# Softmax sums of a 16-head attention: from VectorE reductions to products with ones

### What is the reference?

```python
q = (x @ Wq + bq).reshape(B, N, NUM_HEADS, HEAD_DIM)
k = (y @ Wk + bk).reshape(B, M, NUM_HEADS, HEAD_DIM)
v = (y @ Wv + bv).reshape(B, M, NUM_HEADS, HEAD_DIM)
scale = 1.0 / np.sqrt(HEAD_DIM)
scores = jnp.einsum('bnhd,bmhd->bhnm', q, k) * scale
attn = jax.nn.softmax(scores, axis=-1)
out = jnp.einsum('bhnm,bmhd->bnhd', attn, v).reshape(B, N, IMAGE_DIM)
h = jax.nn.relu(out @ W1 + b1)
return h @ W2 + b2
```

### What does the change do?

The sums leave VectorE's reductions. After the four products of a batch with the values, TensorE makes four more of the same turned probabilities with a block `head_ones` (128x32), whose results lie in the same bank beside those of the values: each output feature has the sum of its own head beside it. GpSimd no longer scales the probabilities, and TensorE's turn waits for the exponential in place of the scaling. The heads are picked in every unit, values and sums together (128x256), into a buffer of two slots; VectorE then takes the reciprocal of the picked sums (128x128) and multiplies (128x128) into `oT`. The values of a unit now wait for that of the unit two before it.

```diff
@@ -185,7 +185,9 @@
             p1_own[:, 0:UW], p1_own[:, UW:2 * UW], spare[:, 0:UW], spare[:, UW:2 * UW],
             stage[:, 0:UW], wt_raw[:].rearrange("p k f -> p (k f)")[:, 0:UW])]
         pT1 = xc[:].rearrange("p (n g) q -> p n g q", g=G1)
-        gmax, gsum, ginv = (sb(n, [P, 2, 8 * GU]) for n in ("gmax", "gsum", "ginv"))
+        gmax = sb("gmax", [P, 2, 8 * GU])
+        head_out = sb("head_out", [P, 2, 2, P])
+        head_ones = stage[:, 8 * P:8 * P + 32]
         oT = yT
         x1.close()
         sb = sb_in(stack)
@@ -223,8 +225,8 @@
         h1_done, h3_done, cb_done, gate_done, a_done, ahi_done, alo_done, y_used, Y_copied = sems(
             "moe", "h1 h3 coef_bc silu act act_hi act_lo y Y_copied")
         yT_turned, x_ready = sems("res", "y_turned x_ready")
-        q1_done, q1_copied, s1_done, sub_done, e1_done, ginv_done, pn_done, pT_done, pT_copied, o1_done, even_done, oT_done = sems(
-            "x1", "q q_copied scores shifted exp recip probs probs_T probs_T_copied o even_heads oT")
+        q1_done, q1_copied, s1_done, sub_done, e1_done, ones_done, pT_done, pT_copied, o1_done, even_done, oT_done = sems(
+            "x1", "q q_copied scores shifted exp ones probs_T probs_T_copied o even_heads oT")
         oh_done, ol_done, m_done, r_done, rh_done, rl_done, Y1_done, Y1_copied = sems(
             "mlp", "o_hi o_lo hidden relu relu_hi relu_lo y y_copied")
         u_done, g_done, gh_done, gl_done, gsq_done, gadd_done, ss_done, std_done, rs_done, Y2_done, Y2_copied = sems(
@@ -259,9 +261,13 @@
 
             return [0, 1] if u == U1_LAG else [u - U1_LAG] if u > U1_LAG + 1 else []
 
-        def o1_heads(s):
-
-            return ps[:, 6 + s % 2, :].rearrange("p (b h q) -> p h b q", b=4, h=2)
+        def o1_heads(u, r):
+
+            return ps[:, 6 + u % 2, :].rearrange("p (b h q) -> p b h q", b=4, h=2)[:, :, r]
+
+        def picked(u):
+
+            return head_out[:, u % 2].rearrange("p k (b q) -> p (k b) q", b=2)
 
         def q1_bank(n):
 
@@ -494,18 +500,16 @@
 
             for n in range(NC):
                 inverse_root(3, n)
+            link(pool.memset(head_ones, 0.0))
+            link(pool.memset(head_ones[0:M, 0:16], 1.0))
+            pool.memset(head_ones[M:2 * M, 16:32], 1.0).then_inc(ones_done, 1)
+            pool.wait_ge(ones_done, 1)
             pool.wait_ge(masks_done, 1)
-            for j in range(HP):
-                mask_keys(1, j)
-            for u in range(NU):
-                if u < 2 * HP:
-                    mask_keys(2 + u // HP, u % HP)
-                pool.wait_ge(ginv_done, u + 1)
-                pool.tensor_tensor(unit_rows(u), unit_rows(u), bc(ginv[:, u % 2], M), ALU.mult).then_inc(pn_done, 1)
-                if u >= 9 and u % 4 == 1:
-                    o1_low((u - 9) // 4)
-            o1_low(NC - 2)
-            o1_low(NC - 1)
+            for n in range(1, NC):
+                for j in range(HP):
+                    mask_keys(n, j)
+            for n in range(NC):
+                o1_low(n)
             for n in range(NC):
                 inverse_root(4, n)
             for n in range(NC):
@@ -691,15 +695,16 @@
                         act.wait_ge(o1_done, b - 3)
                     copy(pT1[:, b % 4].rearrange("p g q -> p (g q)"), ps[:, 4 + b % 2, :]).then_inc(pT_copied, 1)
 
-            def pick_even(s):
-
-                act.wait_ge(o1_done, 4 * (s + 1))
-                ot = oT[:, 4 * M * s:4 * M * (s + 1)].rearrange("p (b q) -> p b q", b=4)
-                nc.scalar.activation(ot, o1_heads(s)[:, 0], ACT.Copy, scale=mask2[:, 0:1]).then_inc(even_done, 1)
+            def pick_even(u):
+
+                act.wait_ge(o1_done, 2 * (u + 1))
+                if u >= 2:
+                    act.wait_ge(oT_done, u - 1)
+                nc.scalar.activation(picked(u), o1_heads(u, 0), ACT.Copy, scale=mask2[:, 0:1]).then_inc(even_done, 1)
 
             def o1_high(n):
 
-                act.wait_ge(oT_done, 2 * n + 2)
+                act.wait_ge(oT_done, 4 * (n + 1))
                 copy(chunk(xT_hi, n), chunk(oT, n)).then_inc(oh_done, 1)
 
             def mlp_relu(n):
@@ -719,8 +724,8 @@
                 nc.scalar.activation(chunk(yT, n), ps[:, 2 + n % 2, :], ACT.Identity, bias=bb1[:]).then_inc(Y1_copied, 1)
 
             for u in range(NU + U1_LAG):
-                if u > U1_LAG + 1 and (u - U1_LAG) % 2 == 0:
-                    pick_even((u - U1_LAG - 2) // 2)
+                for v in values_units(u - 1):
+                    pick_even(v)
                 if u == U1_LAG:
                     for n in range(1, NC):
                         q1_out(n)
@@ -738,7 +743,7 @@
                     mlp_relu(1)
                     mlp_out(0)
                 if u == NU + 2:
-                    pick_even(NU // 2 - 1)
+                    pick_even(NU - 1)
                     o1_high(NC - 1)
                     mlp_relu(2)
                     mlp_out(1)
@@ -1042,17 +1047,12 @@
                     dve.wait_ge(pT_done, 2 * (u - 5))
                 nc.vector.tensor_tensor(unit_rows(u), sc, bc(gmax[:, u % 2], M), ALU.subtract).then_inc(sub_done, 1)
 
-            def sums1(u):
-                dve.wait_ge(e1_done, u + 1)
-                link(nc.vector.reduce_sum(gsum[:, u % 2], unit_rows(u), axis=AX))
-                if u >= 2:
-                    dve.wait_ge(pn_done, u - 1)
-                nc.vector.reciprocal(ginv[:, u % 2], gsum[:, u % 2]).then_inc(ginv_done, 1)
-
-            def pick_odd(s):
-                dve.wait_ge(even_done, s + 1)
-                ot = oT[:, 4 * M * s:4 * M * (s + 1)].rearrange("p (b q) -> p b q", b=4)
-                nc.vector.scalar_tensor_tensor(ot, o1_heads(s)[:, 1], mask2[:, 1:2], ot, ALU.mult, ALU.add).then_inc(oT_done, 1)
+            def pick_odd(u):
+                dve.wait_ge(even_done, u + 1)
+                link(nc.vector.scalar_tensor_tensor(picked(u), o1_heads(u, 1), mask2[:, 1:2], picked(u), ALU.mult, ALU.add))
+                link(nc.vector.reciprocal(head_out[:, u % 2, 1], head_out[:, u % 2, 1]))
+                nc.vector.tensor_tensor(oT[:, P * u:P * (u + 1)], head_out[:, u % 2, 0], head_out[:, u % 2, 1],
+                                        ALU.mult).then_inc(oT_done, 1)
 
             def mlp_low(n):
                 for m in range(2):
@@ -1061,14 +1061,12 @@
             for u in range(NU + U1_LAG):
                 if u < NU:
                     soft1(u)
-                if 1 <= u <= NU:
-                    sums1(u - 1)
-                if u > U1_LAG + 1 and (u - U1_LAG) % 2 == 0:
-                    pick_odd((u - U1_LAG - 2) // 2)
+                for v in values_units(u - 1):
+                    pick_odd(v)
 
                 if u >= NU:
                     if u == NU + U1_LAG - 1:
-                        pick_odd(NU // 2 - 1)
+                        pick_odd(NU - 1)
                     mlp_low(u - NU)
             add_back(1, 0, 2)
             mlp_low(3)
@@ -1445,10 +1443,13 @@
 
             def values1(batch):
                 pe.wait_ge(pT_copied, batch + 1)
-                s, b = divmod(batch, 4)
+                u, b = divmod(batch, 2)
                 for g in range(G1):
                     feat = slice(32 * g, 32 * (g + 1))
-                    last = mm(ps[feat, 6 + s % 2, b * P:(b + 1) * P], V1[:, batch, feat], pT1[:, b, g, :], start=True, stop=True)
+                    mm(ps[feat, 6 + u % 2, b * P:(b + 1) * P], V1[:, batch, feat], pT1[:, batch % 4, g, :], start=True, stop=True)
+                for g in range(G1):
+                    last = mm(ps[32 * g:32 * (g + 1), 6 + u % 2, (2 + b) * P:(3 + b) * P], head_ones, pT1[:, batch % 4, g, :],
+                              start=True, stop=True)
                 last.then_inc(o1_done, 1)
 
 
@@ -1485,9 +1486,11 @@
                         project1(n)
                     pe.wait_ge(q1_copied, NC)
                 for v in values_units(u):
-                    pe.wait_ge(pn_done, v + 1)
-                    if v >= 4 and v % 2 == 0:
-                        pe.wait_ge(oT_done, v // 2 - 1)
+                    pe.wait_ge(e1_done, v + 1)
+                    if v == 0:
+                        pe.wait_ge(ones_done, 1)
+                    if v >= 2:
+                        pe.wait_ge(oT_done, v - 1)
                     for b in range(2):
                         probs_turn(2 * v + b)
                     for b in range(2):
```

### What does the profiler show before the change?

One profiled execution on the slowest core, in us unless ns is written; L12 is line 12 of the kernel. 1 busy time (PEld: TensorE's weight loads), 2 busy tenths in 40 slices (PEclk: granted clock), 3 DMA queues, 4 the chain that ended last, 5 costly groups with the idle time before them and its releaser, 6 DMA issues.

```text
span 1221.0 us, 15948 instructions
## 1 busy us (share of the span) xinstructions
PE 1135.4 (93%) x5356; PEld 847.5 (69%) x5356; DVE 883.8 (72%) x1537; ACT 682.9 (56%) x838; POOL 290.1 (24%) x192
## 2 busy tenths in 40 slices
PE   5999999999999999999999999999998699868767
PEld 4666677777777777777777777777776577645446
DVE  5777776677777777766667777777774678878878
ACT  3555555665655555556665555556555354455656
POOL 5432221331111111111221111111112100065531
PEclk9899999999999999999999999999999799988988
DMA  6000000000000000000000000000000000000001
GB/s 167 20 20 20 3 10 1 1 1 0 0 0 0 0 0 0 0 0 0 0 0 0 0 0 0 0 0 1 1 1 1 1 1 1 1 1 1 1 1 35
DMA packets 8973, 8.75 MB, mean 7 GB/s; under 512 B 3011, under 2 KB 7686, under 8 KB 8838
## 3 DMA queue, kind: packets, MB, share of 16 engines
q1 hardware_dynamic: 4758, 6.40, 1.7%
q10 hardware_dynamic: 4176, 1.84, 0.6%
HBM read 7.19 MB, written 1.05 MB: 7 GB/s over the span
## 4 chain that ended last, share of the span: by engine, by line
PE 81%; DVE 12%; ACT 2%; issue 2%; DMA 1%; POOL 1%; DVEq 0%; ACTq 0%
PE ps L1140 22%; PE ps L1142 21%; PE ps L1141 21%; PE ps L1168 10%; PE ps L1316 2%; DVE max_part L847 2%; DVE p_lo L862 2%; DVE gmax L1040 1%; DVE x_centred L808 1%; PE ps L1147 1%; DVE gsum L1047 1%; DMA ctxT<-in_ctxT_dram 1%; DVE tile_stats L789 1%; PE ps L1372 1%; PE ps L1174 1%
## 5 line engine op out<-in xcount | busy, mean ns | idle before, releaser
L559 ACT ACTIVATE p_hi<-ps 128x1024 fp32r<-128x1024 f32 x256 | 263.3, 1028 | 367.6 <-PE ps L1142 367.6
L847 DVE TENSOR_REDUCE max_part<-ps 128x1 f32<-128x512 f32 x512 | 337.3, 685 | 85.2 <-PE ps L1168 84.9
L447 POOL TENSOR_TENSOR p_lo<-p_full,p_hi 128x1024 fp32r<-128x1024 f32 x64 | 152.1, 2395 | 687.4 <-ACT p_full L565 687.4
L565 ACT ACTIVATE p_full<-ps 128x1024 f32<-128x1024 f32 x256 | 261.2, 1020 | 0.0
L862 DVE TENSOR_TENSOR p_lo<-p_full,p_hi 128x1024 fp32r<-128x1024 f32 x192 | 240.6, 1253 | 7.8 <-ACT p_full L565 6.8
L1168 PE MATMUL ps<-ctxT_hi,q_hi 96*128 96x512 f32 x512 | 206.8, 413 | 9.6 <-DVE max_part L847 9.1
L1140 PE MATMUL ps<-q_hi,ctxT_hi 100*128 100x512 f32 x512 | 206.1, 402 | 0.9 <-DVE q_hi L857 0.9
L1140 PE MATMUL ps<-p_hi,ctx_hi 128*97 128x512 f32 x512 | 204.4, 399 | 1.1 <-DVE p_lo L862 0.6
L1142 PE MATMUL ps<-q_hi,ctxT_lo 100*128 100x512 f32 x512 | 202.7, 396 | 0.0
L1142 PE MATMUL ps<-p_hi,ctx_lo 128*97 128x512 f32 x512 | 202.1, 395 | 0.0
L1141 PE MATMUL ps<-q_lo,ctxT_hi 100*128 100x512 f32 x512 | 202.1, 395 | 0.0
(11 more groups left out here) (246 smaller groups left out, 1260.7 us busy)
## 6 DMA issues: line engine op xcount, KB each, us to landing
weight_stage<-in_w_dram SPq DMA_DIRECT2D x3, 576.0 KB, 3.5
x_tok<-in_x_dram ACTq DMA_DIRECT2D x4, 256.0 KB, 6.2
out_dram<-x_tok SPq DMA_DIRECT2D x4, 256.0 KB, 2.4
ctx_k<-in_ctx_dram ACTq DMA_DIRECT2D x1, 768.0 KB, 14.8
ctxT<-in_ctxT_dram SPq DMA_DIRECT2D x1, 768.0 KB, 9.3
wq0T<-in_wq_dram SPq DMA_DIRECT2D x1, 512.0 KB, 3.9
wo<-in_wo_dram SPq DMA_DIRECT2D x1, 512.0 KB, 11.2
wk0T<-in_wk_dram SPq DMA_DIRECT2D x1, 384.0 KB, 5.2
```

Source lines behind the costliest of these rows:

```text
L447: pool.tensor_tensor(p_lo[:, j % 4, :], p_f[:, j % 2, :], f32(p_hi[:, j % 4, :]), ALU.subtract).then_inc(pl_pool_done, 1)
L559: nc.scalar.activation(p_hi[:, j % 4, :], src, ACT.Exp, scale=SCORE0).then_inc(ph_done, 1)
L565: nc.scalar.activation(p_f[:, j % 2, :], src, ACT.Exp, scale=SCORE0).then_inc(pf_done, 1)
L847: nc.vector.reduce_max(mx_part[:, k // NC, k % NC:k % NC + 1], ps[:, max_bank(k, first), :], axis=AX).then_inc(mx_read, 1)
```

### What were the times without the change?

| | before |
|---|---|
| median of 3 runs | 1224.59 us |
| the profiled execution: its own time, its span | 1222.77 us, 1221.0 us |
| share of the span busy: TensorE, VectorE, ScalarE, GpSimd | 93%, 72%, 56%, 24% |
| first subtraction of the second attention starts at | 1083.4 us |
| subtractions of unit 4 and of the last unit, 15, start at | 1104.88 us, 1147.95 us |
| VectorE busy from 1120 to 1140 us | 19.65 us, granted TensorE clock 1.00 |
| TensorE busy from 1120 to 1140 us | 14.18 us |
| granted TensorE clock from 1080 to 1100, and from 1100 to 1120 us | 0.72, 0.86 |

### What was predicted before the run?

The prediction had TensorE's round of about 4.0 us, beside VectorE's 3.95, bound the loop. Loop 1.3, start 0.8 and tail 2.5 us summed to +4.6 us, forecasting 1229.0 us, range 1223.5 to 1235.0 us.

### What happened to the run time?

About level: a run takes 0.39% more time than it did.

| | before | changed |
|---|---|---|
| median of 5 runs each | 1224.59 us | 1228.89 us |
| ratio to the kernel before, 95% interval | 1 | 1.0039, 1.0028 to 1.0050 |
| the profiled execution: its time, its span | 1222.77, 1221.0 us | 1228.89, 1227.2 us |
| VectorE busy | 883.8 us | 885.1 us |
| GpSimd busy | 290.1 us | 259.6 us |

The account below looks back on a forecast made before the run.

Parts of the forecast that it names:

- The direction: Whole kernel: chance 0.65 for slower by over 0.2%, 0.22 for within 0.2%, 0.13 for faster by over 0.2%.
- that of the loop: Second attention's loop: twelve units at 0.1 us each cost about 1.3 us.
- the three added operations: VectorE, each unit: pick 0.41 us with its link, reciprocal 950 ns, small multiply about 0.2 us, given as 1.58 us.
- the reciprocal: VectorE, each unit: 128 elements take 253 + 112 x 6.25 = 950 ns, by the step between 12 and 16 elements.
- VectorE's unit: VectorE in the loop: 1.57 us removed, 1.58 us added, so it gains nothing and stands at 3.95 us.
- the products with ones: TensorE: four more products a batch, 0.42 us, 0.85 us a unit, of which about 0.8 us is not hidden.
- the engine that sets the pace: Loop after the change: TensorE's round of about 4.0 us beside VectorE's 3.95 us.
- TensorE round: Loop: turn, copy, four sets of products and scores form a round of about 4.0 us.
- the start: Start: unit 2 reached 1.4 us sooner, two units' extra products at the low clock cost about 2.2 us: +0.8 us.
- this wait: TensorE's turn in the loop: it also waits for the division two units back, counted within the round of about 4.0 us.
- the tail: Tail: three units' extra products and the last division before the MLP's third chunk cost about 2.5 us.
- GpSimd: Loop: GpSimd's scaling goes, but nothing waits for it there.

### Why was the prediction right?

The prediction was 1229.0 us, from a sum of 4.6 us over the 1224.59 us of before; measured were 1228.89 us, a ratio of 1.0039 (1.0028 to 1.0050). That the two times lie 0.1 us apart is luck. The direction and its reason, VectorE's wide reciprocal, were right; of the terms, that of the loop was too small and rested in part on the wrong engine. (The working has small slips: 253 + 112 x 6.25 is 953 ns and not 950, and the three added operations are 1.56 us as written and not 1.58.)

**The main cause.** The second attention's loop, 16 units of two sequences each, runs at VectorE's pace, and the change gave VectorE more work than it took away: the reciprocal of the sums went from 16 to 128 elements a row. With that reciprocal cut from 128 to 16 elements alone, the slowdown vanished: 1222.92 us against 1223.44 us for the kernel before on the same chip, ratio 0.9996 (0.9986 to 1.0005), and a unit fell from 4.10 us to 3.58 us, below the 3.91 us of before. The sums now arrive once for every output feature and query, 128 per row and not 16, and the reciprocal is dear per element: 0.25 us for 16 and 0.95 us for 128, that is 6.25 ns for each further element, where a plain operation on two tensors has (1225 - 424)/768 = 1.04 ns, by its means for 1024 elements (the subtraction) and for 256, which stand in the groups of the kernel before:

```profile
L1043 DVE TENSOR_TENSOR p<-ps,gmax 128x1024 f32<-128x1024 f32 x6 | 7.3, 1225 | 0.2
...
L956 DVE TENSOR_TENSOR logit<-logit,tok_max 128x256 f32<-128x256 f32 x1 | 0.4, 424 | 0.0
```

The Trainium skill's page "VectorE: DVE Perf Modes", section "Walkthrough: the 8-slice pipeline in each mode", says that a reciprocal is an iterated division in the hardware with a repeat count of 8; the price per element in this trace, six times that of a plain operation, agrees with it in kind.

**Right: the reciprocal.** It was put at 0.95 us by the step between the durations for 12 and for 16 elements before the change; 0.953 us was measured. The line ran through two durations 25 ns apart and was stretched over 112 elements, but a third row of the trace before lies on it: 178 ns for 4 elements.

**Right in direction, too small in size: VectorE's unit.** The prediction had 1.57 us removed (sum, narrow reciprocal, half a pick) and 1.58 us added (pick, wide reciprocal, multiply), and a loss of 1.3 us in the loop. Measured from start to start, 1.71 us were added: the pick took 0.51 us, not 0.41, and the reciprocal 0.99 us up to the start of the multiply that waits for it, not 0.95. The 0.41 us was the mean of two kinds of rows of the kernel before: six picks of 0.39 us, each right behind a reciprocal of 0.25 us, and two of 0.47 and 0.48 us behind other work. In the changed kernel all take 0.47 or 0.48 us; why the six were shorter, no run shows. The step of the largest-of-64 reduction grew by another 0.03 us. The unit went from 3.91 to 4.10 us, so nine units from the sixth to the last lost 1.70 us.

**Mis-sized: the products with ones, and with them the engine that sets the pace.** The prediction put a set of four products at 0.42 us, so 0.8 us a unit unhidden and a TensorE round (turn, copy, products, scores) of 4.0 us, a little over VectorE's 3.95: in it TensorE set the new pace. The runs have VectorE's own 4.10 us there. The copy and the scores of one unit in the kernel before:

```profile
1123.71 1.07 ACT L520 ACTIVATE x_centred<-ps 128x512 f32<-128x512 f32 x2
...
1125.19 1.13 PE L1436 MATMUL ps<-kT,qT 64*128 64x256 f32 x8
```

From the end of ScalarE's copies to the start of the scores it needed 0.41 us (1124.78 to 1125.19 us), and the changed kernel 0.62 us (1127.19 to 1127.81 us), the same with the narrow reciprocal (1131.68 to 1132.30 us): the doubled products added 0.2 us to the round, not 0.8. In the changed kernel TensorE had its scores ready 0.40 us before VectorE took them. The 0.42 us, read from the chain of waits, was the first set behind a wait; at the full clock the sets start 0.24 to 0.25 us apart, and a following one adds 0.22 to 0.27 us to the chain. Without the products the loop stayed at 4.10 us, and doubling the products in the kernel before left it at 3.91 us, with a ratio of 1.0005 (0.9996 to 1.0015). The products cost where VectorE is not the limit: cutting them from the changed kernel took 2.2 us off the units up to the sixth and 0.7 us off the tail, and brought the ratio from 1.0039 to 1.0018 (1.0009 to 1.0028).

**Right as a sum, with the parts otherwise placed: the start.** Said were 1.4 us gained, as unit 2 no longer stands behind a sum and a reciprocal, and 2.2 us lost to products at the low clock, +0.8 us. Up to unit 6 the changed kernel lost 0.83 us. Unit 2 did come 1.36 us sooner, and unit 3 2.72 us, of which 1.31 was lost again before unit 4; from unit 4 to unit 6 another 2.24 us went. But the products are not the whole loss: the turn of unit 2 waits for the division of unit 0, and TensorE's clock fell to the lower level meanwhile. With the bank given back right after the pick, before the division, the two units from 4 to 6 took 8.19 us in place of 10.11, and the kernel 1226.21 us, a ratio of 1.0024 (1.0013 to 1.0035). Up to unit 6 that saved 2.1 us and cutting the products 2.2 us; how far the two savings overlap was not measured. The prediction named this wait for the round and gave it no price at the start.

**Right as a sum: the tail.** Said were 2.5 us, by three units' extra products and the last division ahead of the MLP's third chunk; measured 2.66 us, against a kernel before whose tail ran in part at the lower clock (granted 0.92 from 1140 to 1160 us, against 1.00). The chain of waits of the changed kernel has the last division whole:

```profile
1168.35 0.48 ACT head_out L703
...
1168.86 0.50 DVE head_out L1052
...
1169.38 0.96 DVE head_out L1053
...
1170.37 0.30 DVE y_T L1054
```

Of these 2.3 us, reciprocal and multiply, about 1.3 us, are new. Taking the products away shortened the tail from 23.35 to 22.67 us, and narrowing the reciprocal as well, at the same full clock, to 21.28 us. So the products cost 0.7 us there and the wide reciprocal 1.4 us. The narrow reciprocal alone shows no gain in its tail, where the granted clock was 0.91.

**Of no effect, as said: GpSimd.** Its 16 scalings of 1.90 us are gone, 30 us of busy time. Nothing in the loop had waited for them by the trace of before: a scaling ended at 1123.33 + 1.90 = 1125.23 us, and the turn that reads it began at 1126.26 us, right behind the scores.

### What carries over to other kernels?

Moving a row sum to TensorE by a block of ones gives it back once for each output column, so a reciprocal after it is as wide as the output. Count that reciprocal at its own price per element before counting the saved reduction. And price a group of short products by the distance between the starts of neighbouring groups, 0.24 us here, and not by the duration of one, 0.42 us; then ask of each stage whether the engine that got the work is the one it waits for.

### What did the runs show of the hardware?

- A reciprocal of 128x128 f32 on VectorE takes 0.953 us and one of 128x16 takes 0.253 us, while a multiply of 128x128 takes 0.292 us.
- Sets of four products with a 128x32 block over 128 columns start 0.24 to 0.25 us apart at the full 2.4 GHz, though the row of each lasts 0.40 to 0.43 us; in the chain the first behind a wait counts 0.42 us and the next 0.22 to 0.27 us. At the lower clock of 1.2 GHz the next sets take 0.43 us. What part of the first set's time is the wait's own delay was not measured.
- Where TensorE stood idle for 3.47 us ahead of a turn, the granted clock was 0.50 from 1106.0 to 1112.7 us and the turn's eight products took 1.94 us; after a gap of 2.16 us, with the clock still at 1.00, they took 1.06 us.
- The same pick of 128x256 out of an accumulation bank took 0.39 us right behind a reciprocal of 0.25 us (six rows of the kernel before) and 0.47 or 0.48 us everywhere else, also after 2.32 us of idle time.
- Rows of VectorE overlap: a pick starts at 1127.64 us under a subtraction that by its row lasts until 1127.73 us. Durations add up to more than the time, so starts are to be subtracted.
